# Attend loads the transposed one-hots that the scores pass stores, and TensorE makes one more product of 512 columns a pair there

**Profiler page.** How to read it: one execution, slowest core, us unless ns; L and a number is a source line. 1 busy time by engine, 2 the same in 40 slices (tenths; PEclk the granted TensorE clock), 3 DMA queues, 4 the chain that set the end, 5 groups by cost and what they waited for, 6 DMA issues and landing times. The chain is left out here.

```text
span 4437.2 us, 127022 instructions
## 1 busy us (share of the span) xinstructions
PE 3407.8 (77%) x30897; PEld 2801.7 (63%) x30898; DVE 3298.1 (74%) x11732; ACT 1348.1 (30%) x6580; POOL 2980.9 (67%) x3315
## 2 busy tenths in 40 slices
PE   2577328888758888569996999969998488887886
PEld 2111116666545555469995999969998377776776
DVE  8999614444467777789997999979998767666666
ACT  0000014344334444442223222232222222222664
POOL 3777767777537777457775777757777277775554
PEclk9799757787775555589997999979999655555787
DMA  6111123333312222311112111121112355555332
GB/s 195 48 50 52 50 75 80 79 81 80 51 40 52 53 52 52 46 46 52 51 52 50 51 51 52 52 49 51 52 51 49 86 153 152 152 153 116 100 97 75
DMA packets 310757, 325.21 MB, mean 73 GB/s; under 512 B 112648, under 2 KB 255161, under 8 KB 310554
## 3 DMA queue, kind: packets, MB, share of 16 engines
q0 software_dynamic: 98496, 203.54, 19.1%
q1 hardware_dynamic: 212183, 120.77, 10.0%
HBM read 252.62 MB, written 71.46 MB: 73 GB/s over the span
## 5 line engine op out<-in xcount | busy, mean ns | idle before, releaser
L921 POOL DMA_INDIRECT hop_gbuf<-table,hop_slot x1122 | 1088.1, 970 | 486.0 <-issue 300.4
L921 POOL DMA_INDIRECT layer_gbuf<-table,layer_slot x880 | 837.1, 951 | 367.8 <-issue 197.5
L1128 PE MATMUL PS<-held,hop_nodes 125*128 125x128 bf16 x14850 | 929.1, 220 | 0.5 <-DVE hop_nodes L1321 0.5
L1128 PEld LDWEIGHTS PS<-held,hop_nodes 125*128 125x128 bf16 x14850 | 881.2, 98 | 10.1 <-DVE hop_nodes L1321 1.7
L1383 DVE TENSOR_TENSOR acc<-PS,acc 125x129 f32 (+3 forms) x2640 | 646.4, 285 | 257.8 <-issue 177.3
L921 POOL DMA_INDIRECT scores_gbuf<-tab_kv,scores_slot x440 | 432.4, 983 | 209.6 <-issue 120.8
L354 POOL DMA_INDIRECT dst_rows<-places_rowbuf,places_placebuf x416 | 431.2, 1037 | 190.2 <-issue 130.3
L1009 ACT COPY hop_lt<-PS 96x256 bf16<-96x256 bf16 x660 | 242.8, 368 | 1032.7 <-PE PS L1145 972.2
L1203 PE MATMUL PS<-hop_hm,hop_S 128*125 128x129 f32 x2640 | 450.2, 294 | 69.0 <-DVE acc L1383 63.0
L1203 PE MATMUL PS<-layer_hm,layer_S 128*125 128x130 f32 (+1 forms) x1760 | 435.9, 392 | 56.0 <-DVE acc L1383 43.3
L1321 DVE TENSOR_SCALAR hop_nodes<-lines,node_id 125x384 bf16 (+1 forms) x1650 | 465.9, 336 | 13.0 <-PE PS L1128 8.0
(11 more groups left out here) (383 smaller groups left out, 6529.8 us busy)
## 6 DMA issues: line engine op xcount, KB each, us to landing
edge_v<-scores_gbuf SPq DMA_DIRECT2D x220, 128.0 KB, 2.1
attend_gbuf<-edge_v SPq DMA_DIRECT2D x220, 128.0 KB
hop_gbuf<-table,hop_slot POOLq DMA_INDIRECT x1122
dst_rows<-places_zeros SPq DMA_DIRECT2D x1, 14960.0 KB
layer_rows<-dst_rows SPq DMA_DIRECT2D x220, 68.0 KB
layer_gbuf<-table,layer_slot POOLq DMA_INDIRECT x880
places_rowbuf<-in_edge_attr_dram SPq DMA_DIRECT2D x51, 256.0 KB
scores_gbuf<-tab_kv,scores_slot POOLq DMA_INDIRECT x440
```

The costliest lines, as they stand in the source:

```text
L921: pool.indirect_dma_start(out=gbuf[:, p, k, :], out_offset=None, in_=table, in_offset=bass.IndirectOffsetOnAxis(ap=slot[:, p, k:k + 1], ax ...
L1128: last = nc.tensor.matmul(local_at[:, b * P:(b + 1) * P], nodes[:, p, i, b * P:(b + 1) * P], held3[:, w0 + i, c, :], start=False, stop=(w0 ...
```

**Old kernel.**

| what | before |
|---|---|
| median of 3 runs | 4439.65 us (4435.41 to 4442.08) |
| the profiled execution's own time | 4438.94 us |
| its span in the profile | 4437.2 us |
| TensorE busy (PE) | 3407.8 us, 77% |
| VectorE busy (DVE) | 3298.1 us, 74% |
| GpSimd busy (POOL) | 2980.9 us, 67% |
| ScalarE busy (ACT) | 1348.1 us, 30% |

**Task.**

```python
qkv = node_states @ qkv_w.T + qkv_b
q, k, v = jnp.split(qkv, 3, axis=1)
scores = (q[tgt] * k[src]).reshape(-1, H, hd).sum(-1) * float(hd) ** (-0.5)
smax = jax.ops.segment_max(scores, tgt, num_segments=N)
ex = jnp.exp(scores - smax[tgt])
denom = jax.ops.segment_sum(ex, tgt, num_segments=N)
w = ex / denom[tgt]
msg = (v[src].reshape(-1, H, hd) * w[:, :, None]).reshape(-1, E)
attn_out = jax.ops.segment_sum(msg, tgt, num_segments=N)
```

**Modification.** The scores pass stores each transposed pair (`lt`, 128 x 2 x 128 bfloat16, 64 KB) in a new array in device memory, `node_lanes`, in front of the V rows; `lt` becomes a ring of five pairs there, and `evacuate` waits for the store of five pairs before. The attend pass no longer casts, transposes or evacuates: it loads `lt` for each pair in front of the V rows, in a ring of ten. After the products of `mix` TensorE makes one more product there, of 512 columns of ones, into bank 6, which nothing reads (the first layer's pass has one already). The diff, cut to its core:

```diff
+    node_lanes = nc.dram_tensor("node_lanes", (P * T, P), BF16, kind="Internal").ap()
...
-                lt = sb("lt", [P, 2, PART, P], {"mlp": F32, "gcn": F16}.get(kind, BF16))
+                LT = {"score": MSGS, "attend": PARTS}.get(kind, 2)
+                lt = sb("lt", [P, LT, PART, P], {"mlp": F32, "gcn": F16}.get(kind, BF16))
...
                             def store_v(g, p):
+                                sp.wait_ge(turned_out, part(g, p) + 3)
                                 sp.wait_ge(landed[p], (g + 1) * landing(p))
+                                sp.dma_start(by_lane(node_lanes)[:, tile(g, p), :], lt[:, p % LT, :, :]).then_inc(lt_landed[p % LT], 16)
                                 sp.dma_start(by_lane(edge_v)[:, tile(g, p), :], gbuf[:, p, :, D:2 * D]).then_inc(stored[p], 16)
...
                             def fetch_v(g, p):
+                                sp.wait_ge(mixed, part(g, p) + 1)
                                 sp.wait_ge(msg_ready, part(g, p) + 1)
+                                sp.dma_start(lt[:, p, :, :], by_lane(node_lanes)[:, tile(g, p), :]).then_inc(lt_landed[p], 16)
                                 sp.dma_start(gbuf[:, p, :, :], by_lane(edge_v)[:, tile(g, p), :]).then_inc(landed[p], 16)
...
+                            if kind == "score":
+                                act.wait_ge(lt_landed[p % LT], g * (16 * PARTS // LT) + (p // LT * 16 + 16))
+                            act.copy(lt[0:parts, p % LT, :, :], turned_at(p, parts) if kind == "mlp" else turned_b(p, parts)).then_inc(turned_out, 1)
...
-                        def copy_nodes(g, p):
-                            act.wait_ge(s_ready, part(g, p) + 1)
-                            act.wait_ge(turned, part(g, p) + 1)
-                            act.copy(Sb[:, p, :, :], S[:, p, :, :]).then_inc(nodes_ready, 1)
...
-                            pipeline(act, [(9, pick_meta), (7, copy_nodes), (6, evacuate), (3, exponent)])
+                            pipeline(act, [(9, pick_meta), (3, exponent)])
...
-                            pe.wait_ge(turned_out, q + 3)
+                            if kind == "attend":
+                                pe.wait_ge(lt_landed[p], g * 16 + 16)
+                            else:
+                                pe.wait_ge(turned_out, q + 3)
...
                             last.then_inc(mixed, 1)
-                            if kind == "mlp":
+                            if kind in ("mlp", "attend"):
                                 nc.tensor.matmul(bank(6, P, 512), ones_b[:, :], steady[:, :], start=True, stop=True)
...
-                                      "attend": [(6, turn), (5, mix), (1, total)]}[kind])
+                                      "attend": [(5, mix), (1, total)]}[kind])
...
                         if kind == "score":
+                            v.memset(lt[:, :, :, :], 0.0).then_inc(blanked, 1)
```

More of the change, by code:

```diff
@@ L833, in edge_pass @@
                     rows_in = [sem(f"rows_in{p}") for p in range(PARTS)]
+                if kind in ("mlp", "attend"):
                     steady = sb("steady", [P, 512], BF16)
+                    steady_made = sem("steady_made")
                 dl = (lambda p: mslot[:, p, :, 2]) if kind == "rel" else (lambda p: mslot[:, p, :, 1])
@@ L852, in edge_pass @@
                 if kind in ("score", "attend"):
+                    lt_landed = [sem(f"lt_landed{p}") for p in range(PARTS)]
+                if kind == "score":
                     Sb = sb("Sb", [P, PARTS, PART, WN], BF16)
+                if kind in ("score", "attend"):
                     product_seen = sem("product_seen")
@@ L856, in edge_pass @@
                     dmax = sb("dmax", [P, MSGS, PART, HEADS])
-                    nodes_ready, shifted = sem("nodes_ready"), sem("shifted")
+                    shifted = sem("shifted")
                     stored = [sem(f"stored{p}") for p in range(PARTS)]
@@ L881, in edge_pass @@
                     cand = acc[:, :, :].rearrange("p k c -> p (k c)")[:, 0:HEADS * T].rearrange("p (h t) -> p h t", h=HEADS)
+                    blanked = sem("blanked")
                     off_ready, off_spread, link2 = sem("off_ready"), sem("off_spread"), sem("link2")
@@ L958, in store_v @@
                             def store_v(g, p):
+                                sp.wait_ge(turned_out, part(g, p) + 3)
                                 sp.wait_ge(landed[p], (g + 1) * landing(p))
+                                sp.dma_start(by_lane(node_lanes)[:, tile(g, p), :], lt[:, p % LT, :, :]).then_inc(lt_landed[p % LT], 16)
                                 sp.dma_start(by_lane(edge_v)[:, tile(g, p), :], gbuf[:, p, :, D:2 * D]).then_inc(stored[p], 16)
+                            for p in range(LT):
+                                sp.sem_inc(lt_landed[p], 16)
                             for p in range(PARTS):
                                 sp.sem_inc(stored[p], 16)
+                            sp.wait_ge(blanked, 1)
                             pipeline(sp, [(0, store_v)])
@@ L965, in _ @@
                                 sp.wait_ge(stored[p], (TURNS + 1) * 16)
+                            for p in range(LT):
+                                sp.wait_ge(lt_landed[p], (NQ // LT + 1) * 16)
                         if kind == "attend":
                             def fetch_v(g, p):
+                                sp.wait_ge(mixed, part(g, p) + 1)
                                 sp.wait_ge(msg_ready, part(g, p) + 1)
+                                sp.dma_start(lt[:, p, :, :], by_lane(node_lanes)[:, tile(g, p), :]).then_inc(lt_landed[p], 16)
                                 sp.dma_start(gbuf[:, p, :, :], by_lane(edge_v)[:, tile(g, p), :]).then_inc(landed[p], 16)
@@ L973, in _ @@
                     def _(act):
-                        if kind != "gcn":
+                        if kind not in ("gcn", "attend"):
                             act.sem_inc(turned_out, 2)
@@ L1008, in evacuate @@
                             act.wait_ge(mixed, q + 1)
-                            act.copy(lt[0:parts, p % 2, :, :], turned_at(p, parts) if kind == "mlp" else turned_b(p, parts)).then_inc(turned_out, 1)
+                            if kind == "score":
+                                act.wait_ge(lt_landed[p % LT], g * (16 * PARTS // LT) + (p // LT * 16 + 16))
+                            act.copy(lt[0:parts, p % LT, :, :], turned_at(p, parts) if kind == "mlp" else turned_b(p, parts)).then_inc(turned_out, 1)
                         def relu(g, p):
@@ L1076, in _ @@
                             act.wait_ge(cleared, 2)
+                            act.wait_ge(blanked, 1)
                             act.sem_inc(back_out, 1)
@@ L1102, in _ @@
                             pe.sem_inc(msg_ready, PARTS)
-                        pe.sem_inc(mixed, 2)
-                        if AHEAD:
+                        pe.sem_inc(mixed, PARTS if kind == "attend" else 2)
+                        if kind == "mlp":
                             pe.sem_inc(turned, PARTS)
@@ L1112, in _ @@
                             pe.wait_ge(pairs_made, 2)
-                        if kind == "mlp":
-                            pe.wait_ge(cleared, 1)
+                        if kind in ("mlp", "attend"):
+                            pe.wait_ge(steady_made, 1)
                         def pick_local(g, p):
@@ L1139, in turn @@
                             else:
-                                pe.wait_ge(nodes_ready if kind == "attend" else s_ready, q + 1)
+                                pe.wait_ge(s_ready, q + 1)
                             for k in range(PART):
@@ L1164, in mix @@
                             at = [pe.snap(pe_windows[p * PART + k], min_val=0, max_val=(NW - 1) * PITCH) for k in range(PART)] if kind in ("score", "attend") else None
-                            pe.wait_ge(turned_out, q + 3)
+                            if kind == "attend":
+                                pe.wait_ge(lt_landed[p], g * 16 + 16)
+                            else:
+                                pe.wait_ge(turned_out, q + 3)
                             pe.wait_ge(used, q + PARTS - 1)
                             for k in range(PART):
-                                lhs = lt[:, p % 2, k, :]
+                                lhs = lt[:, p % LT, k, :]
                                 if kind == "mlp":
@@ L1249, in _ @@
                         v = nc.vector
+                        if kind in ("mlp", "attend"):
+                            v.memset(steady[:, :], 1.0).then_inc(steady_made, 1)
                         if kind != "score":
@@ L1283, in _ @@
                             if kind == "mlp":
-                                v.memset(steady[:, :], 1.0).then_inc(cleared, 1)
                                 v.memset(hm[:, :, :, D + 1:D + 2], 1.0).then_inc(cleared, 1)
@@ L1295, in _ @@
                             if kind != "attend":
-                                dve.wait_ge(cleared, 3)
```

(3 more changed lines are left out.)

**After the run.** About level: a run takes 0.41% less time than it did.

The kernel takes 4420.87 us (median of 5 runs, 4417.05 to 4425.06) against 4439.65 us before: a ratio of 0.9959, 95% interval 0.9947 to 0.9972, or 18.8 us less. The span of the profiled execution falls from 4437.2 to 4415.3 us.

What follows compares the result with a forecast made beforehand. Attend was put between TensorE's sum with waits (271 us) and VectorE's floor (242 us), at about 267 us, saving 38 us; scores, paced by GpSimd's gathers, unchanged. Predicted 4402 us, 8 times in 10 between 4376 and 4428 us.

Steps and rivals of the forecast that it cites:

- no engine was full: Attend, before the change: TensorE busy four fifths, VectorE 0.7 of a stretch, at 13.9 us a turn.
- VectorE's register load and the loop with ScalarE made the waits: Attend: VectorE stands 1.8 us a turn, making TensorE wait 1.5 us; the loop ties ScalarE to TensorE, 45.7 us of waits.
- removing the loop would itself shorten the pass: Attend: without cast, transpose and evacuation, the pass takes about 267 us and saves 38 us.
- the product costs about what the transposes cost: Attend, TensorE: two transposes (72.8 us) go and one product of 512 columns comes, taken as about even.
- the clock would stay near its full level: Attend: the product fills TensorE's idle time, keeping the clock near full, worth about 0.1 us a pair against the first stretch.
- the length of attend: Attend pass: about 305 us for 22 turns before, about 267 us after, a saving of 38 us.
- The sum for TensorE: Attend, a turn: 10 x 1.0 us of TensorE, 1.5 for VectorE's load, about 0.8 for its own: 12.3 us, 271 in all.
- VectorE's floor of 242 us: Attend: VectorE needs at least 10 x 0.92 + 1.8 = 11.0 us a turn, or 242 us.
- the store in scores would not be seen: Scores: GpSimd's gathers set the pace at 2.5 us a pair; a 64 KB store beside them, ring of five, stays hidden.
- the strongest way to the other side: Scores: stores slow the gathers or hold the evacuation by 0.3 us a pair, costing 66 us, leaving 4468 us; slower 0.09.

Runs made afterwards that it cites:

- the fastest kernel here: The kernel after, with VectorE's attend offsets loaded once and one load of transposed one-hots for two pairs: 4374.86 us, ratio 0.9853 to the kernel before.

**Why the prediction was right in direction and twice too large.**

The kernel went from 4439.65 to 4420.87 us where 4402 us had been forecast. The main cause of the 18.8 us: the added product holds TensorE's clock up, and it pays because the loads have taken transposes, cast and copies out of the loop between TensorE and ScalarE. The attend pass, from VectorE's first one-hot to its last, fell from 298.0 to 273.5 us. With the loads but without the product it took 297.2 us at a granted clock of 0.71; with the product but with the loop left in it took 288.3 us at 0.96. And the gain ends there because VectorE still stops 1.9 us at the first pair of each turn to load its offsets: with the offsets loaded once for the whole pass (all later turns then add to the first turn's windows) attend took 257.4 us, and 226.1 us when SyncE was also given fewer transfers to issue.

- **That no engine was full, and that VectorE's register load and the loop with ScalarE made the waits.** This held. ScalarE's waits for the transposes (45.7 us) went with the loop, VectorE's stop stayed (42.0 us after), and taking the stop out alone moved the kernel from 4420.87 to 4409.79 us.
- **That removing the loop would itself shorten the pass.** It did not: loads without the product left attend at 297.2 us. The forecast did not see that TensorE without its transposes is granted less clock (0.71 in place of 0.82), and the median product of the sums then takes 431 ns in place of 352.
- **That the product costs about what the transposes cost.** Roughly: 72.8 us of transposes went, and 81.7 us of the product are in the trace after, where 197 of 220 are recorded; all 220 would be about 91 us, an estimate from these two numbers.
- **That the clock would stay near its full level, worth 0.1 us a pair.** It rose from 0.82 to 0.91 only. While VectorE stops, TensorE stands up to 1.8 us, and behind 13 of the 22 stops the clock falls to its lower level (1.2 GHz): four products of the sums take 1.27 us in place of 0.72. From stop to stop these turns take 12.67 us on average, against 12.34 us in the six whole turns without such a fall. The Trainium skill, in "TensorE: Matmul & The Clock Gate", section "HAM oscillation — how this bites in real kernels", tells of a kernel whose wait at each step lets the clock fall, so that every step pays for it again; the trace agrees in kind, in 13 turns and not in every one, and the clock is 1.00 from 4120 to 4340 us in the kernel with the stops taken out and fewer transfers to issue.
- **The term that was mis-sized: the length of attend, 305 us before and 267 us after, a saving of 38 us where 24.5 us were measured.** The sum for TensorE, 12.3 us a turn (ten pairs of 1.0, 1.5 for VectorE's load, 0.8 for its own), was near: 273.5 us over 21.9 turns are 12.5 us, of which TensorE is busy 9.9 and idle 2.6 (190.31 of 240 us busy). Two steps around that sum failed. It was set against 305 us that include 7.0 us at the pass's ends (298.0 us from one-hot to one-hot), which stay. And the result was moved below the sum, to 267 us, towards VectorE's floor of 242 us, with no reason from a row; TensorE's work and its waits both stayed, and the pass took 6.5 us more than that. 7.0 and 6.5 are the 13.5 us by which the saving was too large; with the 4.3 us of the store, below, they are nearly all of the 19 us that the kernel's forecast missed. That the sum itself came out near is in part luck: the 1.0 us a pair was read where the granted clock was 0.91, the 0.1 us that a full clock was to be worth was left out of the sum, and 0.91 is what the kernel after got.
- **That the store in scores would not be seen.** It cost 4.3 us (565.3 to 569.6 us from the first gather to the last), and 6.6 us (571.9 us) when the store was added alone to the kernel before. That is a fifteenth of the 66 us that the strongest way to the other side had named, but a sixth of what attend wins. The gathers took 436.7 us of GpSimd in place of 432.4, with no more idle time between them; nine of them were longer than 1.5 us, against three before.
- **What the forecast did not name:** SyncE's issue, two transfers in 1.165 us and ten pairs in 11.9 us, lies just below the 12.5 us of a turn. Alone it costs nothing now, as loading two pairs by one transfer left attend at 273.3 us; it becomes the limit as soon as VectorE's stops go.

The 2.2 us a turn that VectorE's stops cost (273.3 against 226.1 us, both with one transfer for the one-hots of two pairs) are nearly all the stop itself. With the stops, the six turns in which the clock did not fall take 12.34 us there too; without them a turn takes 10.43 us. The difference is 1.91 us, and the stop is 1.90. The lower clock behind 13 of the stops adds 0.4 us to each of these; 22 x 1.9 and 13 x 0.4 are 47.0 us, and 47.2 us were measured.

Still open: why the store makes a few of the gathers longer; whether fewer than 512 columns would hold the clock as well, as no other size was tried; and what a wait of TensorE costs that is left in the fastest kernel here, about 1.2 us once a turn. It comes once a turn, as TensorE's load of its own offsets does, though the profile puts it down to VectorE.

**What to carry to other kernels.**

When work is taken from TensorE in a stage that already runs at a reduced clock, ask what the clock will do with the rest: here the lighter pass ran no faster until idle time was filled with a product that nobody reads. Set a sum per turn against the measured time per turn, from one instruction to the same one, and not against a stage with its ends. And when one engine's fixed stop sets the pace, find the next floor before removing it: here SyncE's issue held the pass at 257 us, and 31 of the 47 us that could be won lay behind it.

**What the runs showed of the hardware that was not expected.**

- Less work on TensorE lowered its mean granted clock from 0.82 to 0.71, and one product of 512 columns a pair raised it to 0.91 with the loop removed and 0.96 with the loop in place.
- From one stop of VectorE to the next, a turn in which the clock fell took 0.33 us longer in the kernel after (12.67 against 12.34 us), and about 1.05 us longer with the product alone, where the loop is in place (13.97 against 12.92 us).
- A load of 20 registers on VectorE stops it for 1.9 us in nearly every turn and 2.1 us at most (42.0 us in attend), and nothing of VectorE runs meanwhile.
- SyncE's issue of a transfer of 128 rows shows 0.33 us in the trace, but the next one starts 0.51 to 0.65 us after it, a mean of 0.58 us. The Trainium skill, in "DMA: Bandwidth & Descriptors", section "Issuing engines are not separate DMA queues", has it that issuing from several engines saves only the time on the sequencer, and that this time is usually small beside the transfer. Here it is 0.58 us against 2.1 us (median) from issue to landing of a load of the one-hots, and yet with VectorE's stops taken out it was a limit of its own, as one transfer of 128 KB in place of two of 64 KB took attend from 257.4 to 226.1 us. Issuing from a second engine was not tried.
